# Self attention's prologue in a decoder layer: weights spread on chip, another order of the first steps

## The chip, the cores and the metric

The kernel runs on all 8 cores of one Trainium2 chip. Each core computes 4 of the 32 sequences by itself and exchanges nothing with the others. The metric is the device time of the slowest core in microseconds. Each core has TensorE (matrix products), VectorE, ScalarE and GpSimd (POOL) as engines of calculation, and SyncE (SP), which issues most of the loads. Engines run their own instruction lists and meet by semaphores.

## What is computed

One decoder layer, of which only the first two parts bear on the change (the third, a mixture of 8 experts with a gate and a shared expert, follows at the end):

```python
q = einsum('btc,hdc->bthd', x, Wq)          # 16 heads of 8, x is [32, 56, 128]
k = einsum('btc,gdc->btgd', x, Wk)          # 4 groups, each used by 4 heads
v = einsum('btc,gdc->btgd', x, Wv)
p = softmax(where(causal, q @ k.T * 8**-0.5, -inf))
x = layernorm(x + (p @ v) @ Wp.T + bp)
# cross attention: 8 heads of 64 over a context of 1500 rows of 96
x = layernorm(x + softmax((x @ Wq2) @ (ctx @ Wk2).T * 64**-0.5) @ (ctx @ Wv2) @ Wo + bo)
x = layernorm(x + experts(x))
```

## The kernel before, in words

**Order.** The function `schedule` (L61 to L157) writes one long list of items such as ("S1", 0, 2). Every engine walks the same list and does its own part of each item that it knows; so moving an item moves it on all engines. Within an engine the list is the order of execution; an instruction that waits holds up all that stand behind it. SyncE walks it too: at an item "ct", "v" or "w" it issues the load that refills the buffer just used.

**Self attention, in pairs.** Two sequences (2 x 56 = 112 rows) make a pair p; there are two pairs a core. S0k and S0q project keys, values and queries (TensorE), with weights padded so that each head of 8 values stands three times in a group of 32 rows: once as the rounded value, twice for the remainder's products. ScalarE writes the rounded parts `k_hi` and `q_hm` (L731, L720), VectorE the rest (`k_s`, L870; `q_s`, L862). S1 (four items a pair) multiplies to find each row's maximum, which VectorE reduces (L877); S2 transposes these and VectorE adds them into the queries (L883). S3 (four) makes scores again, each with its exp on ScalarE (L738); S4 (L511) multiplies by values; ScalarE copies the result to `m_pl`; O transposes and VectorE divides; S5 to S8 are the output projection, the first norm (`stats1` and `x1`, with rstd from POOL) and the queries of the cross attention (`xq_hi` and `xq_lo`). The masks for S1 and S3 are cast by ScalarE from `cst` (item `masks`). TensorE's results of these items go through two lanes of two PSUM banks each.

**Products.** `prod_qk` and `prod_vo` multiply the cross attention's weights with each other once, in quarters (L595, L606); `qk_out` and `vo_out` copy them out in halves.

**Cross attention.** For each sequence n TensorE computes 12 "maxima" items (L616, 112 x 500 scores each, two alternating banks), VectorE reduces each (L924), and after the twelfth it writes `negm` (L927), which TensorE turns into a row of the queries (`mrow`, L560) and ScalarE copies. Only then can the scores of sequence n start (`scores`, 12 steps of three matmuls, L637 to L639). Exps, remainders `p_lo` and sums run with them, and in the same steps the maxima of sequence n + 1 are placed by the table `paces`. The maxima of sequence 0 stand in the prologue; the table `between` puts the second pair's self attention and splits of weights, keys ("ct") and values ("v") between them.

**Fills.** `fill` (L704) multiplies a zeroed buffer into a PSUM bank that nobody reads: 8 at the start, 5 after S0q and the masks, 1, 2, 2 and 3 later.

**Loads at the start.** ScalarE's queue issues `sw` in two pieces: the keys', values' and sign columns (163 columns, semaphore `swk_ld`), then the padded query weights (512 columns, `sw_ld`). SyncE's queue issues `xt`, `cst`, the weights of `prod_qk` (`wqk`), three key chunks, and more.

Of the kernel before, what the change touches and what calls it, by code (L numbers as in the profile page):

```python
# [18 lines left out]
PT = 2 * T  # L19
# [37 lines left out]
SW_COLS = Q_COLS + SG * 32 + SG * SD + 3  # L57
# [3 lines left out]
def schedule():  # L61
# [12 lines left out]
    def groups(name, p, *gs):  # L74
# [23 lines left out]
    paces = {0: (0, 1, 1, 1, 1, 2, 2, 2, 2), 1: (0, 1, 2, 1, 2, 1, 2, 1, 2), 2: (1, 1, 2, 1, 2, 1, 2, 1, 1)}  # L98
# [82 lines left out]
def bass_decoder_layer(nc, x_t, x_n, ctx_n, ctx_t, s_w, s_wp_t, s_bias, x_wqk, x_wvo, gate_w, w_all, consts, out):  # L181
    with ExitStack() as ctx:
# [15 lines left out]
        def sems(names):  # L198
# [76 lines left out]
        wt = two("wt", [PT, EX])  # L275
        silu_s = p_s[:, :, :].rearrange("p g n -> p (g n)")
# [16 lines left out]
        xt_ld, sw_ld, swk_ld, cst_ld, wqk_ld, wvo_ld, swp_ld, bias_ld, gw_ld, xn_ld, v_ld = sems(  # L293
            "xt_ld sw_ld swk_ld cst_ld wqk_ld wvo_ld swp_ld bias_ld gw_ld xn_ld v_ld")
# [150 lines left out]
        def _(pe):  # L445
# [270 lines left out]
        def _(act):  # L716
# [85 lines left out]
            def masks(item):  # L802
                act.wait_ge(cst_ld, 16)
                copy(ident_b[:, :], ident[:, 0:PT]).then_inc(masks_set, 1)
                for m in range(2):
                    copy(mask_b[:, m, :, :], over(cst[0:PT, None, 128 + m * PT:128 + (m + 1) * PT], [PT, SJ, PT]))\
                        .then_inc(masks_set, 1)
                copy(ident_r[:, :], ident[0:PT, 0:PT]).then_inc(masks_set, 1)
# [43 lines left out]
        def _(dve):  # L852
# [7 lines left out]
            def S0q(item, p):  # L860
# [4 lines left out]
            def S0k(item, p):  # L865
# [166 lines left out]
            stages = {"S0q": S0q, "S0k": S0k, "S1": S1, "S2": S2, "O": O, "S6": S6, "stats1": stats1, "x1": x1,  # L1032
# [3 lines left out]
            dve.wait_ge(swk_ld, 16)  # L1036
# [144 lines left out]
```

## Time and profile before

| | |
|---|---|
| median of 3 runs | 156.55 us (155.64 to 157.27) |
| the profiled execution's own time | 157.02 us |
| its span, on the slowest core (7) | 155.2 us |
| spans of the 8 cores | 151.6 to 155.2 us |
| busy: PE, DVE, ACT, POOL | 137.7, 105.8, 90.5, 66.7 us |

The span runs from a core's first instruction to its last; the profiled execution's own time is 1.8 us longer than that of core 7. PE is TensorE's matmuls, PEld its weight loads, DVE is VectorE, ACT ScalarE, POOL GpSimd; an engine's name with a q is its queue. Matmuls are pipelined, so a row's duration is longer than the distance to the next one.

### The profile page before, as it was taken

How to read it: one execution, taken by the hardware profiler on the slowest of the kernel's cores; microseconds unless marked ns; L12 is line 12 of the kernel's file. 1: busy time of each engine (PE TensorE's matmuls, PEld its weight loads, DVE VectorE, ACT ScalarE, POOL GpSimd, SP SyncE). 2: the span in 40 equal slices, each digit the busy share in tenths (PEclk: the TensorE clock that was granted, in tenths of full speed). 3: DMA queues.
4: the chain of work that ended last, by engine and by line, in shares of the span. 5: the costliest groups of instructions: out<-in, count | busy, mean ns of one | idle time of the engine just before them, and what ended most of it. 6: DMA issues, size and time to landing. Idle time of an engine off the chain costs nothing.

```text
span 155.2 us, 2209 instructions; the slowest of 8 cores (151.6 to 155.2 us)
## 1 busy us (share of the span) xinstructions
PE 137.7 (89%) x735; PEld 104.9 (68%) x735; DVE 105.8 (68%) x224; ACT 90.5 (58%) x161; POOL 66.7 (43%) x73
## 2 busy tenths in 40 slices
PE   6499998999797999988989999997999978999960
PEld 2365655763475878866868788886887857868840
DVE  0316516599379893699896989387658597698542
ACT  3041663487299459785969768867578523444420
POOL 8904407146879635837376493435440001401001
PEclk9999999999999999999999999999999999999997
DMA  4999832004565330413340002200000000000000
GB/s 82 203 241 197 193 144 72 0 0 104 152 175 176 106 87 12 108 43 99 105 151 0 0 0 65 87 0 0 0 0 0 4 0 2 0 2 4 15 0 15
DMA packets 4819, 10.26 MB, mean 66 GB/s; under 512 B 676, under 2 KB 2900, under 8 KB 4808
## 3 DMA queue, kind: packets, MB, share of 16 engines
q1 hardware_dynamic: 4520, 9.78, 24.3%
q10 hardware_dynamic: 288, 0.35, 1.1%
q8 instruction: 6, 0.10, 0.3%
q14 instruction: 5, 0.04, 0.1%
HBM read 10.01 MB, written 0.11 MB: 65 GB/s over the span
## 4 chain that ended last, share of the span: by engine, by line
PE 60%; DVE 23%; DMA 4%; issue 4%; POOL 3%; ACT 3%; POOLq 0%; ACTq 0%; DVEq 0%
DVE mx L924 6%; PE ps_a L616 6%; PE ps_u L652 5%; PE ps_u L654 5%; PE ps_u L653 5%; DVE p_lo L932 4%; DMA sw<-in_s_w 4%; PE ps_b L637 4%; PE ps_b L638 4%; PE ps_b L639 4%; DVE r_ln L947 3%; PE ps_b L695 2%; PE ps_a L670 2%; PE ps_a L672 2%; PE ps_a L671 2%
## 5 line engine op out<-in xcount | busy, mean ns | idle before, releaser
L924 DVE TENSOR_REDUCE mx<-ps_a 112x1 f32<-112x500 f32 x48 | 30.8, 670 | 8.4 <-PE ps_a L616 8.2
L932 DVE TENSOR_TENSOR p_lo<-p_whole,p_hi 125x896 fp32r<-125x896 f32 x24 | 31.0, 1295 | 5.2 <-ACT p_whole L818 5.2
L816 ACT ACTIVATE p_hi<-ps_b 125x896 fp32r<-125x896 f32 x24 | 22.1, 920 | 18.6 <-PE ps_b L639 18.4
L818 ACT ACTIVATE p_whole<-ps_b 125x896 f32<-125x896 f32 x24 | 21.9, 913 | 0.0
L1080 POOL TENSOR_TENSOR ct_lo<-ct_raw,ct_hi 96x500 fp32r<-96x500 f32 x12 | 15.8, 1322 | 9.6 <-ACT ct_hi L720 9.6
L616 PE MATMUL ps_a<-ct_hi,xq_hi 96*112 96x500 f32 x48 | 18.5, 413 | 1.6 <-DVE mx L924 1.4
L652 PE MATMUL ps_u<-p_hi,v_hi 125*97 125x448 f32 x48 | 18.3, 382 | 0.7 <-DVE p_lo L932 0.7
L1086 POOL TENSOR_TENSOR v_lo<-v_raw,v_hi 125x384 fp32r<-125x384 f32 x12 | 13.1, 1096 | 12.4 <-ACT v_hi L720 12.4
L637 PE MATMUL ps_b<-xq_hi,ct_hi 97*125 97x448 f32 x48 | 17.9, 373 | 0.0
L638 PE MATMUL ps_b<-xq_lo,ct_hi 96*125 96x448 f32 x48 | 17.7, 368 | 0.0
L654 PE MATMUL ps_u<-p_hi,v_lo 125*96 125x448 f32 x48 | 17.6, 366 | 0.0
L653 PE MATMUL ps_u<-p_lo,v_hi 125*97 125x448 f32 x48 | 17.5, 365 | 0.0
L639 PE MATMUL ps_b<-xq_hi,ct_lo 96*125 96x448 f32 x48 | 17.5, 365 | 0.0
L1060 POOL TENSOR_TENSOR rstd<-mv,eps 112x1 f32<-112x1 f32 x6 | 3.0, 497 | 32.2 <-DVE mv L902 32.2
L1092 POOL TENSOR_TENSOR gu_lo<-w_raw,gu_hi 128x768 fp32r<-128x768 f32 x6 | 11.2, 1863 | 12.9 <-ACT gu_hi L720 12.8
L831 ACT ACTIVATE p_s<-ps_a 112x256 f32<-112x256 f32 x18 | 6.9, 385 | 12.9 <-PE ps_a L672 12.8
L616 PEld LDWEIGHTS ps_a<-ct_hi,xq_hi 96*112 96x112 f32 x48 | 8.2, 174 | 6.7 <-issue 5.5
L1092 POOL TENSOR_TENSOR wd_hl<-w_raw,wd_hl 128x768 fp32r<-128x768 f32 x3 | 7.8, 2608 | 7.7 <-ACT wd_hl L720 7.7
L695 PE MATMUL ps_b<-wd_hl,v_hi 128*112 128x256 f32 x36 | 10.4, 341 | 0.4 <-DVE v_lo L1018 0.4
L637 PEld LDWEIGHTS ps_b<-xq_hi,ct_hi 97*125 97x125 f32 x48 | 8.9, 186 | 2.7 <-ACT xq_hi L720 0.5
L1013 DVE SCALAR_TENSOR_TENSOR ct_raw<-ps_a,wt,p_s 112x256 f32<-112x256 f32 x16 | 7.7, 482 | 4.2 <-ACT p_s L831 3.9
L638 PEld LDWEIGHTS ps_b<-xq_lo,ct_hi 96*125 96x125 f32 x48 | 9.0, 188 | 1.0
(216 smaller groups left out, 286.4 us busy)
## 6 DMA issues: line engine op xcount, KB each, us to landing
w_raw<-in_w_all SPq DMA_DIRECT2D x9, 384.0 KB, 4.0
ct_raw<-in_ctx_t SPq DMA_DIRECT2D x12, 187.5 KB, 6.1
v_raw<-in_ctx_n SPq DMA_DIRECT2D x4, 562.5 KB
p_whole<-in_x_wqk SPq DMA_DIRECT2D x1, 448.0 KB, 8.3
p_whole<-in_x_wvo SPq DMA_DIRECT2D x1, 448.0 KB, 9.7
sw<-in_s_w ACTq DMA_DIRECT2D x1, 256.0 KB, 6.6
cst<-in_consts SPq DMA_DIRECT2D x1, 180.0 KB, 6.8
xt<-in_x_t SPq DMA_DIRECT2D x1, 112.0 KB, 3.2
```

The lines of the kernel that those rows point to most:

```text
L616: mm(ps_a[k % 2][0:PT, 0:CHUNK], xq_hi[0:CX, n, r * PT:(r + 1) * PT], ct_hi[0:CX, s, chunk * CHUNK:(chunk + 1) * CHUNK], start=True, stop= ...
L637: mm(dst, ct_hi[:, s, keys], xq_hi[:, n, :], start=True, stop=False)
L638: mm(dst, ct_hi[0:CX, s, keys], xq_lo[:, n, :], start=False, stop=False)
L639: ins = mm(dst, ct_lo[:, s, keys], xq_hi[0:CX, n, :], start=False, stop=True)
L652: mm(ps_u[0:CX + 1, 0:XR], v_hi[0:KT, s, t, :], hi, start=(t == 0), stop=False, skip_group_check=True)
L653: mm(ps_u[0:CX + 1, 0:XR], v_hi[0:KT, s, t, :], lo, start=False, stop=False, skip_group_check=True)
L654: ins = mm(ps_u[0:CX, 0:XR], v_lo[0:KT, s, t, :], hi, start=False, stop=(t == NT - 1), skip_group_check=True)
L816: act_f(p_hi[use % 3][0:KT, :, :], src, ACT.Exp, scale=X_SCALE)
L818: act_f(p_raw[use % 2][0:KT, :, :], src, ACT.Exp, scale=X_SCALE).then_inc(exp_raw, 1)
L924: reduce(mx[:, r, chunk:chunk + 1], ps_a[k % 2][0:PT, 0:CHUNK], AX.X, ALU.max).then_inc(a_max, 1)
L932: tt(p_lo[use % 3][0:KT, :, :], p_raw[use % 2][0:KT, :, :], bits(p_hi[use % 3][0:KT, :, :]), ALU.subtract).then_inc(plo_set, 1)
L1092: ptt(lo, w_source(i), bits(hi), ALU.subtract).then_inc(w_pool, 1)
```

## The change

The query weights are loaded once, unpadded (128 columns), in one transfer with the rest of `sw` (291 columns in all, 145.5 KB). POOL zeroes a buffer `wq_all`, which lies in `p_s` and is later overwritten by the exps, and ScalarE copies the weights into it three times. In the schedule both pairs' S0k and S0q come first on TensorE; VectorE's part of them becomes items of their own (`k_low`, `q_low`), of which the second pair's stand behind S2; the masks are cast in two halves around `q_hm`. Products move into other gaps, S3 of pair 0 runs in one piece, S1 of pair 1 starts earlier, and the split of values of sequence 0 stands behind S7. In the maxima single fills are added after the items 2, 5, 6, 8, 9 and 10, two quarters of `prod_vo` move in there, and the first three maxima of sequence 1 move out of the score steps, two to before `mrow` and one behind it.

```diff
-SW_COLS = Q_COLS + SG * 32 + SG * SD + 3
+SW_COLS = C + SG * 32 + SG * SD + 3
...
-    add(("fill", 8, 0), ("S0k", 0), ("S0q", 0), ("masks",), ("fill", 5, 0), ("S1", 0, 0), ("S1", 0, 1), ("fill", 1, 0),
-        ("S1", 0, 2), ("S1", 0, 3), ("ct", 0, 0), ("prod_qk", 0), ("prod_qk", 1), ("qk_out", 0), ("S2", 0), ("ct", 0, 1),
-        ("S0k", 1), ("S3", 0, 0), ("S3", 0, 1), ("prod_qk", 2), ("S3", 0, 2), ("prod_qk", 3), ("S3", 0, 3), ("S0q", 1))
+    add(("fill", 9, 0), ("S0k", 0), ("k_low", 0), ("masks", 0), ("S0q", 0), ("q_low", 0), ("masks", 1), ("S0k", 1),
+        ("S0q", 1), ("S1", 0, 0), ("S1", 0, 1), ("prod_qk", 0), ("S1", 0, 2), ("S1", 0, 3), ("ct", 0, 0), ("prod_qk", 1),
+        ("qk_out", 0), ("S2", 0), ("k_low", 1), ("q_low", 1), ("prod_qk", 2), ("ct", 0, 1))
+    groups("S3", 0, 0, 1, 2, 3)
+    add(("S1", 1, 0))
     groups("S4", 0, 0, 1, 2, 3)
-    add(("qk_out", 1), ("ct", 0, 2), ("fill", 2, 0), ("O", 0), ("S1", 1, 0), ("S5", 0), ("v", 0, 0), ("S6", 0),
-        ("stats1", 0), ("S1", 1, 1), ("prod_vo", 0), ("prod_vo", 1), ("vo_out", 0), ("prod_vo", 2), ("prod_vo", 3),
-        ("x1", 0), ("S7", 0), ("vo_out", 1), ("S1", 1, 2), ("S1", 1, 3), ("S8", 0, 0), ("S2", 1), ("max", 0, 0), ("max", 0, 1),
-        ("S8", 0, 1), ("w", 0))
-
-    between = {2: [("S3", 1, 0)], 3: [("S3", 1, 1), ("xq_lo", 0, 0)], 4: [("v", 0, 1), ("S3", 1, 2)],
-               5: [("S3", 1, 3), ("xq_lo", 0, 1)], 6: [("v", 0, 2)], 7: [("S4", 1, 0), ("S4", 1, 1), ("S4", 1, 2), ("S4", 1, 3)],
-               8: [("w", 1)], 9: [("O", 1), ("ct", 1, 0)], 10: [("ct", 1, 1)], 11: [("fill", 2, 2)]}
+    add(("prod_qk", 3), ("qk_out", 1), ("O", 0), ("ct", 0, 2), ("S1", 1, 1), ("S5", 0), ("S1", 1, 2), ("S6", 0),
+        ("stats1", 0), ("S1", 1, 3), ("prod_vo", 0), ("prod_vo", 1), ("vo_out", 0), ("x1", 0), ("S2", 1), ("S7", 0),
+        ("v", 0, 0), ("S8", 0, 0), ("S3", 1, 0), ("max", 0, 0), ("max", 0, 1), ("S8", 0, 1), ("w", 0))
+
+    between = {3: [("S3", 1, 1), ("xq_lo", 0, 0)], 4: [("v", 0, 1), ("S3", 1, 2)],
+               5: [("S3", 1, 3), ("xq_lo", 0, 1)], 6: [("v", 0, 2), ("prod_vo", 2)],
+               7: [("S4", 1, 0), ("S4", 1, 1), ("S4", 1, 2), ("S4", 1, 3)], 8: [("ct", 1, 0), ("prod_vo", 3), ("vo_out", 1)],
+               9: [("O", 1), ("w", 1)], 10: [("ct", 1, 1)], 11: [("max", 1, 0), ("max", 1, 1)]}
     for k in range(2, MAXES):
         add(("max", 0, k), *between.get(k, ()))
-    add(("mrow", 0), ("fill", 3, 2))
+        if k in (2, 5, 6, 8, 9, 10):
+            add(("fill", 1, 1))
+    add(("mrow", 0), ("max", 1, 2), ("fill", 2, 2))
...
-    paces = {0: (0, 1, 1, 1, 1, 2, 2, 2, 2), 1: (0, 1, 2, 1, 2, 1, 2, 1, 2), 2: (1, 1, 2, 1, 2, 1, 2, 1, 1)}
+    ahead = 3
+    paces = {0: (0, 0, 1, 1, 1, 1, 1, 1, 1, 2), 1: (0, 1, 2, 1, 2, 1, 2, 1, 2), 2: (1, 1, 2, 1, 2, 1, 2, 1, 1)}
...
-                first, count = sum(paces[n][:t]), sum(paces[n][t:t + 1])
+                first, count = sum(paces[n][:t]) + (0 if n else ahead), sum(paces[n][t:t + 1])
...
+        wq_all = p_s[:, :, :].rearrange("p g n -> p (g n)")[:, 0:Q_COLS]
+        wq_pad = wq_all.rearrange("c (j m) -> c j m", j=SJ)
...
             def S0q(item, p):
-                    pe.wait_ge(sw_ld, 16)
+                    pe.wait_ge(wq_set, 3)
...
             def fill(item, count, stage):
-                    pe.wait_ge(vo_set, 2)
+                    pe.wait_ge(vo_set, stage)
...
-            act.dma_start(sw[:, Q_COLS:], s_w[:, Q_COLS:]).then_inc(swk_ld, 16)
-            act.dma_start(sw[:, 0:Q_COLS], s_w[:, 0:Q_COLS]).then_inc(sw_ld, 16)
+            act.dma_start(sw[:, :], s_w).then_inc(sw_ld, 16)
             act.wait_ge(warm_set, 1)
             act_f(table[:, :], warm[:, 0:1], ACT.Exp)
-            act.wait_ge(swk_ld, 16)
+            act.wait_ge(sw_ld, 16)
+            act.wait_ge(wq_zero, 1)
+            for r in range(3):
+                copy(wq_all.rearrange("c (m d) -> c m d", d=32)[:, :, r * SD:(r + 1) * SD],
+                     sw[:, 0:C].rearrange("c (m d) -> c m d", d=SD)).then_inc(wq_set, 1)
...
             def maxima(item, n, k):
+                if k == 0:
+                    wait(dve, negm_set, n)
...
             fill(warm[:, :], 0.0).then_inc(warm_set, 1)
+            fill(wq_all, 0.0).then_inc(wq_zero, 1)
```

## Rows read from the trace of the kernel before

**Rows 1.** The cores: span and mean granted clock of each core.
```profile
core 6: 151.7 us, clock 0.989
core 7: 155.2 us, clock 0.994
```
**Rows 2.** Instructions of L927, core 7 then core 6: durations ns, first and last start us.
```profile
L927 DVE TENSOR_REDUCE negm<-mx x4: 165/166/166, 40.0 to 95.8; 112x4 fp32r<-112x12 f32 x4
...
L927 DVE TENSOR_REDUCE negm<-mx x4: 165/166/166, 36.4 to 92.2; 112x4 fp32r<-112x12 f32 x4
```
**Rows 3.** DMA of core 7: GB/s in 40 slices; issues, KB each, us from issue to landing.
```profile
GB/s 82 203 241 197 193 144 72 0 0 104 152 175 176 106 87 12 108 43 99 105 151 0 0 0 65 87 0 0 0 0 0 4 0 2 0 2 4 15 0 15
...
p_whole<-in_x_wqk SPq DMA_DIRECT2D x1, 448.0 KB, 8.3
...
sw<-in_s_w ACTq DMA_DIRECT2D x1, 256.0 KB, 6.6
cst<-in_consts SPq DMA_DIRECT2D x1, 180.0 KB, 6.8
...
sw<-in_s_w ACTq DMA_DIRECT2D x1, 81.5 KB, 3.0
```
**Rows 4.** DMA issues of core 6.
```profile
sw<-in_s_w ACTq DMA_DIRECT2D x1, 256.0 KB, 4.2
```
**Rows 5.** Timeline of core 7 to 13 us: start, duration, engine, line, tiles, idle before.
```profile
1.32 3.59 PE L704 MATMUL ps_a<-wd_hl 128*128 128x512 bf16 x8 [1.32 <-POOL wd_hl L1045]
...
4.70 0.61 PE L474 MATMUL side<-xt,sw 128*128 128x112 f32 x2
...
6.16 1.35 DVE L870 SCALAR_TENSOR_TENSOR k_s<-k_hi,sw,side 32x112 fp32r<-32x112 f32 x4 [6.16 <-ACT k_hi L731]
...
7.80 2.05 PE L464 MATMUL ps_u<-xt,sw 128*128 128x112 f32 x8 [2.25 <-DMA sw<-in_s_w]
...
10.33 0.29 ACT L720 ACTIVATE ident_b<-cst 128x112 bf16<-128x112 f32 x1
10.46 0.68 DVE L862 SCALAR_TENSOR_TENSOR q_s<-q_hm,sw,ps_u 128x448 fp32r<-128x448 f32 x1 [2.75 <-ACT q_hm L720]
...
11.78 0.58 PE L482 MATMUL side<-mask_b,ident_b 112*112 112x448 bf16 x1
```
**Rows 6.** Timeline of core 6 to 13 us.
```profile
5.37 1.15 PE L464 MATMUL ps_u<-xt,sw 128*128 128x112 f32 x8
...
8.32 0.40 PE L482 MATMUL side<-mask_b,ident_b 112*112 112x448 bf16 x1 [0.72 <-DVE q_s L862]
...
12.40 0.62 DVE L883 TENSOR_TENSOR q_hm<-side,q_s 128x448 fp32r<-128x448 f32 x1 [0.96 <-PE side L493]
```
**Rows 7.** Timeline of core 7, 16 to 26 us: S2 to S6 of pair 0.
```profile
16.41 0.62 DVE L883 TENSOR_TENSOR q_hm<-side,q_s 128x448 fp32r<-128x448 f32 x1 [0.97 <-PE side L493]
...
18.00 0.68 PE L595 MATMUL ps_b<-p_whole 64*128 64x96 f32 x4
...
20.39 0.54 ACT L738 ACTIVATE p_s<-side 112x448 f32<-112x448 f32 x1 [0.60 <-PE side L503]
...
21.16 0.96 PE L511 MATMUL ps_a<-p_s,v_s 112*32 112x448 f32 x8
...
25.41 0.30 DVE L897 TENSOR_TENSOR ps_u<-ps_u,x_rows 112x128 f32<-112x128 f32 x1 [0.76 <-PE ps_u L536]
```
**Rows 8.** Core 7: the maxima to 41.5 us by line, then timeline rows of 30 to 55.
```profile
L924 DVE TENSOR_REDUCE mx<-ps_a 112x1 f32<-112x500 f32 x12 | 7.6, 669 | 0.3 <-PE ps_a L616 0.2
...
30.23 0.70 PE L616 MATMUL ps_a<-ct_hi,xq_hi 96*112 96x500 f32 x2
...
41.50 0.46 PE L637 MATMUL ps_b<-xq_hi,ct_hi 97*125 97x448 f32 x1
...
47.90 0.29 PE L541 MATMUL side<-cst,x_ln 112*128 112x112 f32 x1 [0.94 <-DVE x_ln L906]
...
54.78 0.80 PE L616 MATMUL ps_a<-ct_hi,xq_hi 96*112 96x500 f32 x2
```

More of the change, by code:

```diff
@@ L212, in bass_decoder_layer @@
         sw = sb("sw", [128, SW_COLS])
-        wq_pad = sw[:, 0:Q_COLS].rearrange("c (j m) -> c j m", j=SJ)
-        wk_pad = sw[:, Q_COLS:Q_COLS + 128]
-        wv = sw[:, Q_COLS + 128:SW_COLS - 3]
+        wk_pad = sw[:, C:C + 128]
+        wv = sw[:, C + 128:SW_COLS - 3]
         q_part, k_part, k_ones = (sw[:, SW_COLS - 3 + n:SW_COLS - 2 + n] for n in range(3))
@@ L291, in bass_decoder_layer @@
         y_banks = (ps_b[0][0:PT, 1, 0:2 * C], ps_b[1][0:PT, 0, 0:2 * C])
-        xt_ld, sw_ld, swk_ld, cst_ld, wqk_ld, wvo_ld, swp_ld, bias_ld, gw_ld, xn_ld, v_ld = sems(
-            "xt_ld sw_ld swk_ld cst_ld wqk_ld wvo_ld swp_ld bias_ld gw_ld xn_ld v_ld")
+        xt_ld, sw_ld, wq_zero, wq_set, cst_ld, wqk_ld, wvo_ld, swp_ld, bias_ld, gw_ld, xn_ld, v_ld = sems(
+            "xt_ld sw_ld wq_zero wq_set cst_ld wqk_ld wvo_ld swp_ld bias_ld gw_ld xn_ld v_ld")
         ct_ld = [sem(f"ct_ld{c}") for c in range(CHUNKS)]
@@ L472, in S0k @@
                     pe.wait_ge(xt_ld, 16)
-                    pe.wait_ge(swk_ld, 16)
+                    pe.wait_ge(sw_ld, 16)
                 mm(bank[:, 0:PT], wk_pad, x, start=True, stop=True)
@@ L701, in fill @@
                 if stage:
-                    pe.wait_ge(vo_set, 2)
+                    pe.wait_ge(vo_set, stage)
                 for _ in range(count):
-                    mm(ps_b[0][:, 1, :] if stage else ps_a[0][:, :], warm[:, 0:128], warm[:, :], start=True, stop=True)
+                    mm(ps_b[0][:, stage - 1, :] if stage else ps_a[0][:, :], warm[:, 0:128], warm[:, :], start=True, stop=True)
             stages = {"S0q": S0q, "S0k": S0k, "S1": S1, "S2": S2, "S3": S3, "S4": S4, "O": O, "S5": S5, "S6": S6, "S7": S7,
@@ L800, in split_w, with masks @@
                     copy(gw_hl[0][:, :], gw[:, :]).then_inc(gw_hi_set, 1)
[L802 to L808, printed above, removed]
+            def masks(item, m):
+                if m == 0:
+                    act.wait_ge(cst_ld, 16)
+                    copy(ident_b[:, :], ident[:, 0:PT]).then_inc(masks_set, 1)
+                copy(mask_b[:, m, :, :], over(cst[0:PT, None, 128 + m * PT:128 + (m + 1) * PT], [PT, SJ, PT]))\
+                    .then_inc(masks_set, 1)
+                if m:
+                    copy(ident_r[:, :], ident[0:PT, 0:PT]).then_inc(masks_set, 1)
             def exp(item, n, u):
@@ L858, in free, with q_low @@
                 return lane_free[turn(item)[0]]
-            def S0q(item, p):
+            def q_low(item, p):
+                item = ("S0q", p)
                 dve.wait_ge(q_hi_set, p + 1)
@@ L863, in S0q, with k_low @@
                     .then_inc(free(item), 1)
-            def S0k(item, p):
+            def k_low(item, p):
+                item = ("S0k", p)
                 bank = bank_of(item)
@@ L1030, in put @@
                 normalized(norm(("out", p)), p, xn[:, p, :], r_ln[p][:, :], out_set)
-            stages = {"S0q": S0q, "S0k": S0k, "S1": S1, "S2": S2, "O": O, "S6": S6, "stats1": stats1, "x1": x1,
+            stages = {"q_low": q_low, "k_low": k_low, "S1": S1, "S2": S2, "O": O, "S6": S6, "stats1": stats1, "x1": x1,
                       "xq_lo": rest_of_queries, "max": maxima, "lo": probs_lo, "Y": Y, "stats2": stats2,
@@ L1035, in _ @@
                       "split": split_hid, "out": last, "put": put}
-            dve.wait_ge(swk_ld, 16)
+            dve.wait_ge(sw_ld, 16)
             dve.wait_ge(filled, FILLS)
@@ L1120, in self_weights @@
 def self_weights(wq, wk, wv):
-    q = np.zeros((C, SJ, SG, 32), np.float32)
+    q = wq.reshape(SG, SJ, SD, C).transpose(3, 1, 0, 2)
     k = np.zeros((C, SG, 32), np.float32)
-    heads = wq.reshape(SG, SJ, SD, C).transpose(3, 1, 0, 2)
     keys = wk.transpose(2, 0, 1)
     for r in range(3):
-        q[:, :, :, r * SD:(r + 1) * SD] = heads
         k[:, :, r * SD:(r + 1) * SD] = keys
```

## The prediction

> **What bounds the kernel now.** I read the cores first, then one instruction that ends the prologue on each core, then the DMA issues, then the timelines of the slowest and a quick core side by side. The cores differ by 3.5 us at the same work [rows 1]. The fourth reduction of the maxima (`negm`, L927) shows where the difference arises: the first one stands at 40.0 on core 7 and at 36.4 on core 6, the last ones 55.8 later on both [rows 2], and the span ends 115.2 and 115.3 us after the first. So the end is the first `negm` plus 115.2, and everything before it lies on the path. Core 7 loses its time at the very start: the second part of `sw` (256 KB, issued at 1.16) lands 6.6 us later [rows 3], against 4.2 on core 6 [rows 4]. S0q therefore starts at 7.80 on core 7 and at 5.37 on core 6, and S1 at 11.78 against 8.32 [rows 5, 6].
>
> The array's level matters too. The granted clock is 1.00 in nearly every stretch, but the eight fills from 1.32 are 0.43 us apart for 512 columns, the lower level (1.2 GHz). On core 6, without a pause, S0q takes 1.15; on core 7, after 2.25 us without a matmul, 2.05 [rows 5, 6]. From S1 to the addition of S2 core 7 needs 4.63 us and core 6 4.08. In the maxima stage VectorE is the bound: 12 reductions are 7.6 us with 0.3 us of idle ahead of them in all [rows 8], and two `xq_lo` and one `O` fill the rest of the time from the first maximum (30.23) to `negm`.
>
> A 1% difference (1.6 us) is what a measurement of this kernel tells from no change. The sum is made against the profiled execution (157.0, span 155.2); the median is 0.5 lower, and since the change narrows the spread of the cores I take no more off.
>
> **The first load and the spreading.** `sw` shrinks from 337.5 KB to 145.5 KB in one transfer. By [rows 3] 81.5 KB land at 0.74 + 3.0 = 3.7 and all 337.5 at 7.75, so 145.5 KB lie between: a straight line gives 4.7. Bounds: 3.7 (as small as the first part) and 7.75 (nothing won). ScalarE then makes three copies of 128 x 128; the nearest is the 0.29 of `ident_b` [rows 5], so 0.9 in all, to 5.65 (bounds 0.6 and 1.1). POOL's new 128 x 512 zeroing runs in the first 2 us, ahead of other memsets which S0k needs only after the fills; nothing. A ninth fill puts S0k at 5.13 instead of 4.70, and S0q 0.67 later at 5.80, when the spreading is done. Even at 2.05 S0q ends by 7.85.
>
> ScalarE now has `k_hi` at about 6.1, then the first half of the masks, then `q_hm`. The masks wait for `cst`, which landed at 8.0 [rows 3]; q_hm, k_hi(1) and all else on ScalarE queue behind that wait. Core 7's two landings, 7.75 and 8.0, lie side by side, and 192 KB less at the 200 GB/s or so of this stretch [rows 3] is 1.0 us: `cst` at 7.0. `ident_b` and one mask take 0.8, to 7.8; q_hm starts at 7.9, takes 0.54 (as the exp of the same 448 columns in [rows 7]), `q_low` 0.68, and S1 starts at 9.25. VectorE is not later: k_low from 6.6 takes 1.35 and a copy 0.19. Bounds for S1: 8.75 (early `cst`, the upper level by S0q) and 10.2 (`cst` still at 8.0). That is **-2.5** on core 7. On core 6 it is +0.4, so the cores close up. The Trainium skill (DMA: Bandwidth & Descriptors, "Issuing engines are not separate DMA queues") says transfers of different issuing engines interleave on the same 16 DMA engines; by that rule `cst` gains from the shorter `sw`, and without it the sum would be 0.95 higher, the second rival. No row here separates the two. `wqk` landed at 9.98 and is now wanted one S1 earlier, at about 10.0; it gains the same 1.0, and at worst costs a few tenths.
>
> **S1 to S2.** Between S0q and S1, where five fills stood, PE has the second pair's S0k and S0q (as on core 6, 1.15 for S0q and less for S0k), about what ScalarE and VectorE need in that time. If PE reaches the upper level as on core 6, the stage costs 4.08 instead of 4.63. One product now fills the wait between S1 1 and 2 (costing 0.1 at the third), and S2 has only 0.5 of products ahead instead of 1.1: 0.15 more. **-0.7** (bounds 0 and -0.9).
>
> **S2 to S4.** From S2's addition (16.41) to S4 (21.16) were 4.75 us [rows 7]. Two half products (0.6 each) and the second S0q (0.9 of PE time) stood between the four S3. New: S3 0 starts at +0.68, its exp at +1.31; four exps of 0.54 with two PSUM banks end at +3.5; on VectorE `k_low` and `q_low` of pair 1 end at +2.9, S1(1,0) goes through at +2.95 to +3.35, S4 starts at +3.4. **-1.35** (bounds -0.7 and -1.6). What bounds next is ScalarE's exps. The product moved behind S4 lies in the wait for `m_pl`, as two fills did.
>
> **First norm.** A third S1 reduction now stands on VectorE ahead of S6's addition, which started at 25.41 [rows 7]; the 0.6 of it run up to 0.25 past that. The value split moves off ScalarE and POOL until after S7; it stood just ahead of POOL's share of the norm. **+0.2** (bounds -0.3 and +0.5). S7 to the first maximum stays: the split of 0.5 fits under S8, as `vo_out` did.
>
> **Maxima.** VectorE's work to `negm` is the same. PE gets six fills (0.21 each) and two product quarters (0.95), less one S3, two S2-sized pieces and the old products: about 8.3 us of issue in 9.8. VectorE waits where PE puts more than 0.63 between two maxima: after the seventh as before (S4, 0.93), now also after the eighth and the tenth, 0.3 and 0.2. **+0.4** (bounds 0 and +1.5). Vo_out(1), w(1) and two key splits end on ScalarE ahead of the row copy of `mrow`; ScalarE has slack there, and the exp of S3 moved ahead of the maxima pays for Vo_out; SP's loads keep their order but for one key load a step earlier, with far-off users.
>
> **After negm.** Three maxima of sequence 1 run in the 1.5 us between `negm` (40.0) and the first scores (41.50), where VectorE had nothing; the PE part is 0.2 after mrow, with one fill less: +0.05. In the first 12 score steps PE has three maxima less (0.66) and never two in one step but the last; such pairs took 0.63 to 0.80 instead of 0.44 [rows 8]. One maximum and its wait lie before S7 of pair 1 (47.90), which VectorE and POOL's norm set, and win nothing. That leaves 0.45 + 1.1; against it the last pair now stands one step nearer `mrow`, where PE may wait 0.4. **-1.0** net (bounds -0.2 and -1.8). The other three sequences and the experts are unchanged.
>
> Sum: -2.5 - 0.7 - 1.35 + 0.2 + 0.4 - 1.0 = -4.95, and 157.0 - 5.0 = **152.0 us**. The first `negm` should stand at 36.1 on the slowest core, and the end 114.2 later.
>
> **Rivals.** (1) *Loads better than the line, scores stage at its bound*: S1 at 8.8, the scores stage -1.6: 151.0 or below, 150.6 as its middle. For it: on core 6 S0q came right behind S0k, without a wait for `sw` [rows 6]. Chance 0.12. (2) *ScalarE waits for `cst`*: landing still at 8.0, S1 at 10.2: 153.0. For it: `cst` was the later of the two. Chance 0.13. (3) *PE bounds the maxima*: the fills and products come in the wrong slots, +1.2 more, and mrow's wait eats the scores gain, +1.0: 154.2. Against it: PE catches up within one reduction. Chance 0.10. (4) *The change does not do what it says*: `sw` lands at 7.7 all the same, S0k waits with it, spreading adds 0.9, S1 at 12.6: +3.4 on the sum, 155.4. Against it: the 3.0 of the small part [rows 3]. Chance 0.05. (5) *Slower: the array stays at 1.2 GHz*. The fills behind S0q are gone; if PE's pauses before and between the S1 bring it down and it remains so through the maxima, PE's 8.3 us there become 16.6 against VectorE's 9.4 (+6.8), and 15 us of earlier work stretch as S1 did, 0.55 in 4.1 (+2.0): 152.0 + 0.6 + 8.8 = about 161. It is slower than before only if the low level reaches into the maxima stage; ending before it costs up to 2.6. For it: core 7 dropped a level behind a pause of 2.25. Against it: core 6 kept the upper level through the 0.72 of idle ahead of S1, and went on as fast [rows 6]. [...] Chance 0.05.
>
> **Numbers.** The forecast has 0.55, its own range 151.0 to 153.2. Range for 8 in 10: 150.4 to 154.5, from the middle of rival 1 to just beyond rival 3. Faster by over 1% (below 155.0): 0.55 + 0.12 + 0.13 + 0.10 = 0.90. Within 1%: 0.05 (rival 4). Slower: 0.05 (rival 5).
>
> **What the profile after would show.** `sw` landed before 5.2 on all cores and S0q at 5.8 to 6.1; no idle ScalarE ahead of `ident_b` longer than the end of S0q (else rival 2); S1 at 8.7 to 9.4 on every core, the cores' first `negm` within 1 us; S4 3.4 us behind S2's addition; 10.2 us from first maximum to `negm`; fills 0.21 apart in the maxima (else rival 5); the last `negm` 54.8 behind the first instead of 55.8. The forecast is wrong if S1 starts after 10.3 on the slowest core, or if what is won ahead of `negm` is lost behind it.

## The result and the profile after

The changed kernel takes 154.86 us in the median of four executions (154.74 to 154.95) against 156.47 of the kernel before beside it: a ratio of 0.9876, 95% interval 0.9829 to 0.9922. It is faster by 1.6 us. The forecast was 152.0, with a range up to 154.5, so the direction held and two thirds of the gain are missing. Repeated on another chip (experiment e0 below) it was 154.51 against 157.08, 0.9821 (0.9782 to 0.9860). A few executions in the experiments were slow as a whole (one each of e3 and e4, two of e6, four of e7); they count in the medians and ranges below, and are left out where executions are compared one by one.

The cores of the profiled execution (154.87 us), the view of [rows 1]: span and mean granted clock.

```profile
core 3: 153.1 us, clock 0.981
...
core 6: 153.0 us, clock 0.981
core 7: 151.2 us, clock 0.989
```

The 3.5 us that core 7 stood behind core 6 are gone, but two other cores, 3 and 6, now stand 1 to 2 us behind the rest, and their clock is the lowest. Core 3 ends last; its start answers to [rows 3, 5, 6] (DMA issues: KB, us to landing; timeline: start, duration, engine, line, idle before).

```profile
cst<-in_consts SPq DMA_DIRECT2D x1, 180.0 KB, 3.4
sw<-in_s_w ACTq DMA_DIRECT2D x1, 145.5 KB, 3.2
```
```profile
3.93 0.71 ACT L726 ACTIVATE p_s<-sw 128x128 f32<-128x128 f32 x3 [1.27 <-DMA sw<-in_s_w]
...
5.79 1.82 PE L470 MATMUL ps_u<-xt,p_s 128*128 128x112 f32 x8
...
8.96 0.40 PE L488 MATMUL side<-mask_b,ident_b 112*112 112x448 bf16 x1
...
12.98 0.62 DVE L895 TENSOR_TENSOR q_hm<-side,q_s 128x448 fp32r<-128x448 f32 x1 [0.69 <-PE side L499]
...
16.37 1.13 PE L517 MATMUL ps_a<-p_s,v_s 112*32 112x448 f32 x8
```

The single load lands at 3.9 and the spreading takes 0.7. S0q starts at 5.79 and S1 at 8.96. S2's addition follows 4.02 later and S4 3.39 behind that. On this core all of it is within 0.3 us of the forecast. Over the eight cores S1 stands between 8.07 and 8.96, where it was between 8.3 and 11.8: on cores 0, 2, 4 and 7 S0q takes 1.12 instead of 1.40 to 1.82 and S1 is at 8.07 to 8.20, earlier than the forecast's 8.7 to 9.4. What follows is not as forecast. The reductions to `negm`, core 3 and then core 7, as in [rows 2]:

```profile
L941 DVE TENSOR_REDUCE negm<-mx x4: 166/166/166, 37.5 to 93.6; 112x4 fp32r<-112x12 f32 x4
...
L941 DVE TENSOR_REDUCE negm<-mx x4: 166/166/166, 35.6 to 91.7; 112x4 fp32r<-112x12 f32 x4
```

The first stands at 37.5 on the slowest core, not at 36.1, and the last 56.1 behind it, not 54.8. Three places account for that.

**The clock in the first norm.** Stretches of 2 us of core 3, and below them two of the same stretches of core 1 (PE busy, PEld, DVE, ACT, POOL with counts; granted clock; DMA share; GB/s).

```profile
22.00:24.00 2.00, 1.11 (x8) 0.61 (x6) 1.18 (x3) 1.05 (x3) 1.02 (x2) 1.00 0.44 147
24.00:26.00 2.00, 2.00 (x10) 1.50 (x10) 0.00 (x0) 0.77 (x2) 0.93 (x1) 0.58 0.10 38
26.00:28.00 2.00, 2.00 (x10) 1.73 (x10) 1.18 (x2) 0.54 (x1) 0.00 (x0) 0.57 0.00 0
...
22.00:24.00 2.00, 1.11 (x8) 0.74 (x8) 1.05 (x3) 1.17 (x3) 0.96 (x2) 1.00 0.41 132
24.00:26.00 2.00, 1.77 (x13) 1.27 (x13) 0.04 (x1) 1.07 (x3) 0.93 (x1) 1.00 0.11 34
```

While S6 and the norm run on VectorE and POOL, TensorE has little to do on every core (busy 1.10 to 1.22 of the 2 us from 22). On cores 3 and 6 the clock then goes to the lower level, 1.2 GHz, for nearly 4 us. On cores 1, 4 and 5 it does not, with the same 1.10 to 1.11 ahead, so the thin stretch alone does not decide it. On core 3 the first maximum starts at 26.0, on the six cores without the fall at 24.8 to 25.6, and `negm` comes 11.5 us behind it instead of 10.85. Cores 1 and 5, whose S1 stands within 0.12 us of core 3's, have `negm` at 36.3 against 37.5: the fall costs 1.2 us.

**The maxima stage.** VectorE of core 7, without a fall: its waits for PE behind the first maximum, and `negm` (compare [rows 8], where 0.3 of idle was all). The first row is two reductions with a gap of 0.18 between them.

```profile
30.05 1.43 DVE L938 TENSOR_REDUCE mx<-ps_a 112x1 f32<-112x500 f32 x2
32.10 0.68 DVE L938 TENSOR_REDUCE mx<-ps_a 112x1 f32<-112x500 f32 x1 [0.61 <-PE ps_a L622]
33.26 0.68 DVE L938 TENSOR_REDUCE mx<-ps_a 112x1 f32<-112x500 f32 x1 [0.48 <-PE ps_a L622]
...
35.63 0.17 DVE L941 TENSOR_REDUCE negm<-mx 112x4 fp32r<-112x12 f32 x1
```

The first maximum starts at 24.80, so the stage takes 10.83 against 9.8 before. TensorE does this meanwhile (same core: start, duration, engine, line, tiles):

```profile
29.54 0.67 PE L612 MATMUL ps_b<-p_whole 64*96 64x128 f32 x4
30.14 0.39 PE L710 MATMUL ps_b<-wd_hl 128*128 128x512 bf16 x1
30.18 0.58 PE L622 MATMUL ps_a<-ct_hi,xq_hi 96*112 96x500 f32 x1
30.70 0.96 PE L517 MATMUL ps_b<-p_s,v_s 112*32 112x448 f32 x8
31.58 0.48 PE L622 MATMUL ps_a<-ct_hi,xq_hi 96*112 96x500 f32 x1
31.99 0.67 PE L612 MATMUL ps_b<-p_whole 64*96 64x128 f32 x4
32.60 0.39 PE L710 MATMUL ps_b<-wd_hl 128*128 128x512 bf16 x1
32.64 0.58 PE L622 MATMUL ps_a<-ct_hi,xq_hi 96*112 96x500 f32 x1
```

A product quarter (L612, 0.6) with a fill, then S4 (0.9), then the other quarter (0.6) with a fill stand between four successive maxima. Each puts more than the 0.63 of one reduction there, one behind the other, so PE does not catch up in between. Gap and waits are 0.18, 0.61 and 0.48, ahead of the items 7, 8 and 9 (counted from 0, as in the schedule).

**The row copy of the second sequence.** Core 3 again, 52 to 57 us: VectorE, then PE.

```profile
52.31 0.61 DVE L930 TENSOR_TENSOR xq_lo<-side,xq_hi 96x448 fp32r<-96x448 f32 x1
52.84 1.36 DVE L946 TENSOR_TENSOR p_lo<-p_whole,p_hi 125x896 fp32r<-125x896 f32 x1
54.13 1.25 DVE L938 TENSOR_REDUCE mx<-ps_a 112x1 f32<-112x500 f32 x2
55.41 0.17 DVE L941 TENSOR_REDUCE negm<-mx 112x4 fp32r<-112x12 f32 x1
```
```profile
54.23 0.36 PE L645 MATMUL ps_b<-xq_hi,ct_lo 96*125 96x448 f32 x1
...
55.72 0.52 PE L566 MATMUL side<-ident_r,negm 112*97 112x112 f32 x4 [1.13 <-DVE negm L941]
```

The pace of the maxima among the first 12 score steps ends in a pair at the step just ahead of `mrow`. VectorE has `xq_lo`, a `p_lo` of 1.36, both maxima and `negm` to do there, and TensorE stands still for 1.13 us.

### The profile page after: what moved, and what is told of

The parts are those of the page before. It is cut to its first block, busy times and chain, and to the rows that moved or that the text cites. A ratio compares the mean times of both kernels' runs of the same rounds, so it can differ in the third digit from the quotient of the medians.

```text
span 153.1 us, 2207 instructions; the slowest of 8 cores (151.2 to 153.1 us)
## 1 busy us (share of the span) xinstructions
PE 136.6 (89%) x731; PEld 105.0 (69%) x731; DVE 106.2 (69%) x224; ACT 91.2 (60%) x164; POOL 68.7 (45%) x74
## 4 chain that ended last, share of the span: by engine, by line
PE 61%; DVE 26%; issue 4%; POOL 4%; ACT 2%; POOLq 0%; DVEq 0%
DVE mx L938 7%; PE ps_a L622 6%; DVE p_lo L946 5%; PE ps_u L658 5%; PE ps_u L659 5%; PE ps_u L660 5%; PE ps_b L644 4%; PE ps_b L643 4%; PE ps_b L645 4%; DVE r_ln L961 3%; PE ps_a L710 3%; PE ps_b L701 2%; PE ps_a L676 2%; PE ps_a L678 2%; PE ps_a L677 2%
## 5 line engine op out<-in xcount | busy, mean ns | idle before, releaser
L622 PE MATMUL ps_a<-ct_hi,xq_hi 96*112 96x500 f32 x48 | 19.8, 437 | 2.3 <-DVE mx L938 2.0
L658 PE MATMUL ps_u<-p_hi,v_hi 125*97 125x448 f32 x48 | 18.2, 380 | 0.7 <-DVE p_lo L946 0.7
L1095 POOL TENSOR_TENSOR ct_lo<-ct_raw,ct_hi 96x500 fp32r<-96x500 f32 x12 | 16.7, 1396 | 4.2 <-ACT ct_hi L726 4.2
L1107 POOL TENSOR_TENSOR gu_lo<-w_raw,gu_hi 128x768 fp32r<-128x768 f32 x6 | 12.0, 1992 | 11.7 <-ACT gu_hi L726 11.7
## 6 DMA issues: line engine op xcount, KB each, us to landing
sw<-in_s_w ACTq DMA_DIRECT2D x1, 145.5 KB, 3.2
```

The lines of the kernel that those rows point to most:

```text
L622: mm(ps_a[k % 2][0:PT, 0:CHUNK], xq_hi[0:CX, n, r * PT:(r + 1) * PT], ct_hi[0:CX, s, chunk * CHUNK:(chunk + 1) * CHUNK], start=True, stop= ...
L658: mm(ps_u[0:CX + 1, 0:XR], v_hi[0:KT, s, t, :], hi, start=(t == 0), stop=False, skip_group_check=True)
L1107: ptt(lo, w_source(i), bits(hi), ALU.subtract).then_inc(w_pool, 1)
```

## The experiments

Ratios are to the kernel before, run beside them on the same chip. There were three chips: one for e0 to e3, one for e4 to e7 (157.08 on both) and one for e8 and e9 (156.85). Each execution lists clock and span of every core; an execution "with a fallen core" is one whose slowest core has a mean clock of 0.985 or less. Of 51 executions of the kernel before in these comparisons, 23 have one (median 156.6); in the other 28 the slowest core is at 0.992 or more and takes no less (157.1), so it is late for another reason. Two medians can differ only because one kernel had more executions with a fallen core, so below executions are also compared like with like: without one, and with one.

**e0, the changed kernel again.** 

> The changed kernel again, as the base of its neighbours: 154.7 to 155.0. Theory 1 (clock): in every execution one or two cores fall to the lower level between 24 and 28 us, behind the thin stretch of the first norm, and stand 1.2 us behind the rest; they set the time. Rival (the late core is late for another reason, such as its loads): the longest core shows no stretch with a granted clock under 1.

154.51 (153.75 to 155.09), 0.9821. The six executions fall into two groups: 153.75, 153.93 and 154.06, and 154.96, 155.01 and 155.09. The second group has a fallen core, the first does not. A fall was expected in every execution and came in half of them. In the profiled one cores 2 and 6 fall, in 24 to 28 us, and stand last. So the clock costs 1.1 us where it happens, and without it the kernel is still 1.9 above the forecast.

**e1, an even pace.**

```
-    paces = {0: (0, 0, 1, 1, 1, 1, 1, 1, 1, 2), 1: ...
+    paces = {0: (1, 1, 1, 1, 1, 1, 1, 1, 1), 1: ...
```

> The nine maxima of sequence 1 that remain in the score steps come one a step in steps 0 to 8, instead of from step 2 on with two in step 9. Theory 2 (the change's table puts the twelfth maximum one step before mrow, and PE waits 1.13 us there for negm): the wait goes, mrow of sequence 1 comes 17.1 to 17.3 us behind the first negm instead of 18.2, and the time falls by 0.8 to 1.1, to 153.9. Rival (the later stage is bound by VectorE or ScalarE anyway and returns to its old end): the wait shrinks but the last negm stays 56.0 behind the first, and the time stays within 0.2 of 154.9.

152.99 (152.32 to 153.65), 0.9740 (0.9702 to 0.9779). Core 7, `negm`, and PE ahead of `mrow`:

```profile
L941 DVE TENSOR_REDUCE negm<-mx x4: 166/166/166, 36.3 to 91.0; 112x4 fp32r<-112x12 f32 x4
```
```profile
52.96 0.36 PE L645 MATMUL ps_b<-xq_hi,ct_lo 96*125 96x448 f32 x1
53.16 0.47 PE L566 MATMUL side<-ident_r,negm 112*97 112x112 f32 x4
```

PE goes into `mrow` without a wait, 16.9 us behind the first `negm` instead of 18.2, and first to last is 54.7. That is the size that the prediction had for this stage (54.8), and 1.5 us of the time, more than the 0.8 to 1.1 expected of the experiment. Three of the six executions have a fallen core, as in e0; like with like the gain is 1.4 without one and 1.5 with one. The wait was made by the pace alone.

**e2, TensorE kept busy in the first norm.**

```
-    ("vo_out", 0), ("x1", 0), ("S2", 1), ("S7", 0),
+    ("vo_out", 0), ("fill", 1, 0), ("x1", 0), ("S2", 1), ("fill", 2, 0), ("S7", 0),
```

> Three fills more in the wait of the first norm (one behind the second quarter of prod_vo, two between S2 of pair 1 and S7). Theory 1 (the array falls a level because that stretch holds too little PE work): granted clock 1.00 from 20 to 30 us on all cores, the longest core at 152.2 instead of 153.1, time 153.9. Rival (the fall comes from elsewhere, or the fills delay S7): a core still falls, or all cores get 0.2 longer; time 154.8 or more.

153.75 (153.66 to 155.46), 0.9820 (0.9772 to 0.9869). Core 3:

```profile
22.00:24.00 2.00, 1.55 (x11) 0.82 (x9) 1.20 (x3) 1.02 (x3) 1.04 (x3) 1.00 0.34 117
24.00:26.00 2.00, 1.77 (x12) 1.31 (x13) 0.00 (x0) 1.22 (x3) 0.93 (x1) 1.00 0.00 0
```

Every core keeps 1.00 from 20 to 30 us and the longest span is 152.0. Four of the six executions are at 153.7, the level of e0 without a fallen core, but two are at 155.3 and 155.5 with one, so the mean gain over e0 (0.2 us) is below what six executions can tell. The fills took the fall out of the profiled execution; that they make it rarer in all of them is not shown by this run alone.

**e3, the value products back in the wait of the first norm.**

```
-    ("vo_out", 0), ("x1", 0), ("S2", 1), ("S7", 0), ("v", 0, 0), ...
+    ("vo_out", 0), ("prod_vo", 2), ("prod_vo", 3), ("x1", 0), ("S2", 1), ("S7", 0), ("vo_out", 1), ("v", 0, 0), ...
...
-    6: [("v", 0, 2), ("prod_vo", 2)], ... 8: [("ct", 1, 0), ("prod_vo", 3), ("vo_out", 1)],
+    6: [("v", 0, 2)], ... 8: [("ct", 1, 0)],
```

> The second half of prod_vo and its copy stand again in the wait of the first norm, not between the maxima; the six single fills stay. Theory 1: as the real work is back, no core falls (-0.9 to -1.2). Theory 3 (PE's work between two maxima exceeds VectorE's 0.65 and makes VectorE wait): the time from the first maximum to negm falls from 10.9 by 0.3 to 0.5. Together 153.4 to 153.7. If neither holds, 154.9; if only the clock, 153.8.

152.84, 0.9742 (0.9697 to 0.9788); 153.4 to 153.7 was expected. Core 6, VectorE:

```profile
32.55 1.26 DVE L938 TENSOR_REDUCE mx<-ps_a 112x1 f32<-112x500 f32 x2 [0.23 <-PE ps_a L622]
...
35.51 0.17 DVE L941 TENSOR_REDUCE negm<-mx 112x4 fp32r<-112x12 f32 x1
```

From the first maximum (25.83) to `negm` are 9.68 us, 1.15 less than after the change (0.3 to 0.5 was expected), and one wait of 0.23 is left of the two. Of the five executions compared only one, at 154.32, has a fallen core; the others are at 152.7 to 152.9, against 153.9 of e0 without one. So the gain of 1.1 is that of the maxima stage. The edit also fills the first norm: PE is busy at least 1.55 instead of 1.11 of the 2 us from 22, and no core of the profiled execution falls. One of five against three of six is too few to show that falls got rarer. All runs together do: with the first norm as changed, 14 of 22 executions have a fallen core (the first comparison, e0, e1, e8), with more work in it 5 of 23 (e2, e3, e5, e9).

**e4, the changed kernel without the six single fills among the maxima.**

```
-        if k in (2, 5, 6, 8, 9, 10):
-            add(("fill", 1, 1))
```

> The changed kernel without its six single fills between the maxima; the two quarters of prod_vo stay there. If the fills share in VectorE's waits (my sum had them in PE's 8.3 us), first maximum to negm falls from 10.85 by 0.4 to 0.6 and the time by as much. Rival (they run in PE's own waits and cost nothing; the product quarters alone, with the copy behind them, are the 1.17 that putting them back won): the stage stays within 0.15 of 10.85. If the fills hold the clock up, cores fall to the lower level between the maxima and the time rises above 155.

156.12 (155.20 to 159.19), 0.9953 (0.9919 to 0.9987): slower than with them by 1.6, on a chip where the kernel before takes the same. The stage itself gets shorter by 0.28 (10.55 on core 1), which lies between the two sizes expected. Core 4, behind it:

```profile
34.00:36.00 2.00, 1.33 (x5) 0.78 (x5) 1.93 (x4) 0.24 (x1) 2.00 (x2) 0.74 0.45 130
36.00:38.00 2.00, 2.00 (x9) 1.33 (x8) 1.42 (x3) 0.54 (x1) 0.82 (x1) 0.50 0.83 196
38.00:40.00 2.00, 2.00 (x8) 1.67 (x7) 0.00 (x0) 0.65 (x2) 0.00 (x0) 0.50 0.91 262
```
```profile
L939 DVE TENSOR_REDUCE negm<-mx x4: 165/166/166, 35.2 to 93.9; 112x4 fp32r<-112x12 f32 x4
```

Four of the eight cores (1, 2, 4 and 6) fall to the lower level at the end of the maxima stage and go through the first scores at it, so first to last `negm` becomes 58.7 on this core. Cores 0 and 3 fall in 24 to 28 us. All ten executions have a fallen core, in the changed kernel with its fills (first comparison and e0) seven of ten; without the fills at least four cores of eight have a mean clock of 0.985 or less in each, with them one or two at most in e0. The fills earn their 0.28.

**e5, e1 and e3 together.** 

> Both repairs together: the second half of prod_vo back in the wait of the first norm, and the nine maxima of sequence 1 one a step in steps 0 to 8. If the two losses are in different places they add: 9.7 from first maximum to negm, last negm 54.7 behind the first, longest core 149.8, time 151.4 to 151.6 (ratio 0.965 to 0.967). Rival (what one wins the other had already won): 152.4 or more.

151.59 (151.40 to 152.99), 0.9676 (0.9641 to 0.9711). The gains of 1.5 and 1.7 come to 2.9 together, so the two losses are in different places. Four executions are at 151.4 to 151.7 and two at 152.8 and 153.0. In the profiled one core 4 fell and core 5 did not:

```profile
34.00:36.00 2.00, 1.23 (x7) 0.76 (x6) 1.93 (x5) 0.26 (x1) 2.00 (x2) 1.00 0.31 127
36.00:38.00 2.00, 1.85 (x8) 1.32 (x7) 1.44 (x3) 0.54 (x1) 1.33 (x2) 0.70 0.66 197
38.00:40.00 2.00, 2.00 (x7) 1.63 (x7) 0.68 (x1) 0.99 (x2) 0.08 (x1) 0.50 0.91 280
...
34.00:36.00 2.00, 1.24 (x7) 0.66 (x7) 1.93 (x5) 0.37 (x1) 2.00 (x2) 1.00 0.28 108
36.00:38.00 2.00, 1.86 (x12) 1.35 (x11) 1.55 (x3) 0.54 (x1) 1.44 (x2) 1.00 0.68 198
```

The first three lines are core 4's (span 151.2), the last two core 5's (149.6). The busy time ahead of the fall is the same, 1.23 and 1.24, and 1.21 to 1.24 on the other six, which did not fall either.

**e6, the load and the spreading alone, in the kernel before.**

```
-            act.dma_start(sw[:, Q_COLS:], s_w[:, Q_COLS:]).then_inc(swk_ld, 16)
-            act.dma_start(sw[:, 0:Q_COLS], s_w[:, 0:Q_COLS]).then_inc(sw_ld, 16)
+            act.dma_start(sw[:, :], s_w).then_inc(sw_ld, 16)
...
+            for r in range(3):
+                copy(wq_all.rearrange("c (m d) -> c m d", d=32)[:, :, r * SD:(r + 1) * SD],
+                     sw[:, 0:C].rearrange("c (m d) -> c m d", d=SD)).then_inc(wq_set, 1)
```

> The kernel before with the first part of the change alone: one transfer of 145.5 KB, zeroing by POOL and three copies by ScalarE (into a buffer of its own, since the old order still reads it after the first exps). Order and fills as before. By my sum S1 comes at 8.6 to 9.2 on every core instead of 8.3 to 11.8, first negm at 36.4 to 36.9, cores within 0.7 of each other, time 153.2 to 154.0. Rival (the early load is only paid for by the new order, as cst or the copies come in the way): S1 after 10 on the slowest core, time 155.5 or more.

155.71 (154.37 to 158.85), 0.9896 (0.9863 to 0.9929), 1.4 us; 153.2 to 154.0 was expected. S1 starts at 7.88 to 8.74 on all cores and the spans lie between 151.7 and 153.9. The longest is core 2's, though its S1 is the first of all:

```profile
24.00:26.00 2.00, 1.19 (x5) 1.00 (x5) 0.41 (x1) 0.73 (x2) 0.68 (x2) 0.70 0.10 37
26.00:28.00 2.00, 2.00 (x10) 1.85 (x10) 1.25 (x2) 0.02 (x1) 0.00 (x0) 0.50 0.03 8
```

Its clock fell in 24 to 28 us as on core 3 above: the order of before can have the fall too. Of the eight executions compared three have no fallen core, at 154.37 to 154.56, and five do, at 155.6 to 156.1. Without a fall the part gains 2.6 us, about the term forecast; a fall takes 1.2 of it back, and came more often than not.

In the kernel before, late loads and falls are not separate. In its profiled execution the two cores with the lowest mean clock, 3 and 5, fell at 6 to 12 us, behind their wait for `sw`, and not behind the first norm. Core 3 of the kernel before, S0q (1.15, as on core 6) and the stretch behind it:

```profile
6.62 1.15 PE L464 MATMUL ps_u<-xt,sw 128*128 128x112 f32 x8 [1.64 <-DMA sw<-in_s_w]
...
8.00:10.00 2.00, 2.00 (x7) 0.95 (x5) 0.68 (x1) 2.00 (x6) 0.00 (x0) 0.50 1.03 254
```

Over all its executions 44 cores took 155 us or more; 13 of them have a mean clock of 0.985 or less, much the same share as of all (101 of 408).

**e7, the new order with the padded weights loaded as before.** The edit is e6 the other way round, in the changed kernel.

> The changed kernel with the padded query weights loaded as before (81.5 and 256 KB), all of the order kept: the other half. If the load is what differs between cores, S0q again starts at 5.8 on quick cores and up to 7.8 on slow ones, the cores spread by 2 to 3 us again and S1 comes at 9.0 to 11.3; time 156 to 157.5, more than its base by 1.5 to 2.5. Rival (the new order hides a late load, as S1 waits for k_low and the masks anyway): within 0.5 of its base 154.5.

157.12 (155.20 to 159.28), 1.0014 (0.9981 to 1.0046). Without the slow executions the median is 156.63 of six. The order alone brings 0 to 0.4, which these executions cannot tell from nothing. Core 2:

```profile
6.51 2.05 PE L469 MATMUL ps_u<-xt,sw 128*128 128x112 f32 x8 [0.53 <-DMA sw<-in_s_w]
...
10.46 0.35 PE L487 MATMUL side<-mask_b,ident_b 112*112 112x448 bf16 x1
```
```profile
sw<-in_s_w ACTq DMA_DIRECT2D x1, 256.0 KB, 5.3
```

S1 stands at 8.45 to 10.46 on the eight cores, against 8.07 to 8.96 with the packed load. Cores 0 and 3 fall in 24 to 28 us here too. In the medians the two halves give 1.4 and 0 alone, and together 2.6 in e0 but 1.6 in the first comparison. Like with like, e0 is below e6 by 0.6 without a fallen core (153.9 and 154.5) and by 0.7 with one (155.0 and 155.7). So the order pays 0.6 to 0.7 on top of the load, of 2.45 forecast.

**e8, the changed kernel without the three maxima ahead** of the second sequence; its row copy has its fills and first pace of before.

```
-    add(("mrow", 0), ("max", 1, 2), ("fill", 2, 2))
+    add(("mrow", 0), ("fill", 3, 2))
...
-    ahead = 3
+    ahead = 0
```

> The changed kernel without the three maxima ahead: the old table of sequence 0, the old fills around mrow, all else changed. Theory 2 (the three ahead gain nothing because the table that came with them ends one step too late): the last negm stands 55.8 behind the first instead of 56.1, and the time is that of the base less 0.1 to 0.4 (154.1 to 154.5); the even table, by contrast, made the same three worth 1.1 to 1.3. Rival (the three ahead do gain as they stand and the stage behind them is what grew): 155.3 or more.

154.62 (153.41 to 154.70), 0.9832 (0.9789 to 0.9876): the same as with them (154.51), though four of the six executions have a fallen core. Like with like it is 0.3 to 0.4 less than e0 (153.4 and 153.7 without a fallen core, 154.6 to 154.7 with one), on a chip where the kernel before is 0.2 less. First to last `negm` is 55.8, as before the change. As they stood, the three maxima ahead brought nothing; with an even pace (e1) they bring 1.1 against this kernel, again like with like.

**e9, e5 with more fills**: single ones after the items 3, 4 and 11 too, three instead of one after item 10, three instead of two behind `mrow`.

```
-        if k in (2, 5, 6, 8, 9, 10):
-            add(("fill", 1, 1))
-    add(("mrow", 0), ("max", 1, 2), ("fill", 2, 2))
+        if k in (2, 3, 4, 5, 6, 8, 9, 10, 11):
+            add(("fill", 3 if k == 10 else 1, 1))
+    add(("mrow", 0), ("max", 1, 2), ("fill", 3, 2))
```

> Both repairs, and more fills where a core still fell in half of the executions, behind the tenth maximum: single fills also after 3, 4 and 11, three after 10, three behind mrow. Theory 1 (what is left of the spread is the level of one core after a thin stretch of PE, 34 to 36 us): no core under 1.00 from 20 to 42 us in the profile, and the executions at 152.9 become 151.5 like the others; median 151.4 to 151.7, all within 0.5. Rival (fills in PE's path cost what they save): 152 or more, first maximum to negm over 9.9.

151.66 (151.63 to 151.79), 0.9672 (0.9637 to 0.9706). The median is that of e5, the spread is gone: 0.16 over six executions instead of 1.6. Stretches of core 2, the slowest (149.9 us; the others 149.1 to 149.8):

```profile
34.00:36.00 2.00, 1.59 (x7) 0.70 (x5) 1.93 (x5) 0.27 (x1) 2.00 (x2) 1.00 0.26 76
36.00:38.00 2.00, 2.00 (x14) 1.46 (x12) 1.52 (x3) 0.54 (x1) 1.34 (x2) 1.00 0.75 190
```

PE is busy 1.59 where e5's fallen core had 1.23, and all cores keep 1.00 through 20 to 40 us. First to last `negm` is 54.9 to 55.0 instead of 54.7: the fills cost about 0.2 always and save 1.4 in the executions that would have a fall. Six executions without a fallen core against four of six in e5 are few, so that these fills did it is likely and not shown. A low mean clock does not always cost time either: in two of these executions a core at 0.979 and one at 0.981 are among the quickest (148.7 and 149.2). Against the kernel before this is 5.2 us.

## Why the prediction was wrong

The account of the profiled execution: 152.0 forecast, 154.9 measured. The missing 2.9 are the clock in the first norm (+1.2), the maxima stage (+0.65 beyond its term), the part after `negm` (+1.4), less 0.4 or so won ahead of the maxima. So three steps failed: the clock behind the first norm, which the sum left out, and two waits that it made too small.

- *Load and spreading, -2.5*: right in size. S1 at 8.96 on the slowest core, forecast 9.25. `sw` landed at 3.9 instead of 4.7 and `cst` at 4.6 (1.20 and 3.4) instead of 7.0; I took a straight line in the bytes where the shorter load won more. ScalarE never waited for `cst`, and rival 2 fell. `cst`, issued by SyncE, took 2.9 to 3.9 us over the cores where it had taken 4.3 to 6.8, though only ScalarE's transfer got shorter. That agrees with the Trainium skill (DMA: Bandwidth & Descriptors, "Issuing engines are not separate DMA queues"): transfers of different issuers share the DMA engines. The earlier `sw` did not turn into time on this core, as S0q waits for the fills and S0k. e6 gives 2.6 for this part in the executions without a fallen core and 1.4 in the median: what the median lacks is the clock, below.
- *S1 to S2, -0.7, and S2 to S4, -1.35*: right, with 4.02 and 3.39 us. Core 3 has S0q at 1.82, so PE did not reach the upper level as early as on cores 0, 2, 4 and 7 (1.12). That put its S1 0.8 to 0.9 behind theirs; from S1 on it ran at the upper level, as the term supposed.
- *First norm, +0.2*: the work was right (O to S7 4.99, forecast 5.08), and the clock was the step that failed. By moving two value products out of this wait I saw only that they cost nothing there. They also kept PE busy: [rows 7] stand in a stretch with 1.4 to 1.9 busy of 2 us, after the change it is 1.11. Rival 5 named the mechanism, but only for the start and the maxima; I priced "ending before" at up to 2.6 and gave all of it a chance of 0.05. It happened in every execution of the first comparison (slowest core at 0.980 or 0.981) and in half of e0's. It needs one core of eight, since the slowest counts. What I gave for rival 5 was also misread: core 7 did not drop a level behind its pause, as its fills and S0k were at the lower level already ([rows 5]: 0.61 for S0k, which takes 0.39 at the upper). The falls behind that wait are on cores 3 and 5 (e6). And I took the clock of one execution, whose last core was late and not fallen, for that of all.
- *Maxima, +0.4*: measured +1.05. I left the wait behind S4 (item 7) as before, where it was 0.23, and added 0.3 after item 8 and 0.2 after item 10, as though PE caught up between them. Measured were a gap of 0.18 after item 6, 0.61 after item 7, 0.48 after item 8 and none after item 10, since product quarter, S4 and product quarter follow one another. e3 removes the quarters from there and gives 1.15 back. The fills, which I would have suspected, cost only 0.28 (e4).
- *After `negm`, -1.0*: measured +0.3 between the first and last `negm` (56.1 against 55.8), and +0.1 from the last `negm` to the end. The term that was mis-sized is the 0.4 for PE's wait at `mrow`. I weighed the pair of maxima by what it costs PE, and not by VectorE's queue at that step: `xq_lo`, `p_lo` of 1.36, two maxima of 0.63 and `negm`. It was 1.13, and the even pace (e1) turns 56.1 into 54.7, the forecast 54.8. This and the maxima's waits are what rival 3 described: of the 1.2 it gave the first, 0.65 came, and of the 1.0 it gave the second, 1.4. What stood against it, that PE catches up within one reduction, is what failed. Its 154.2 is near e0's 153.9 without a fallen core; the 154.9 of the first comparison has the fall on top.

What stays open is why one core falls and another doesn't behind the same busy time (cores 3 and 1 of the changed kernel, cores 4 and 5 of e5). The traces show where a fall comes: behind a load wait of the start (the kernel before), behind the first norm where PE is busy 1.1 to 1.2 of 2 us, and behind the maxima. The Trainium skill (TensorE: Matmul & The Clock Gate, "Loop structure matters more than you think") tells matmuls that follow back to back, which stay warm, from matmuls with a long wait between, which run cold. The traces agree in that falls stand behind stretches with little TensorE work; but behind the first norm no long wait was needed, as the longest single wait of PE in 21 to 25 us on core 3 is 0.45 us. What decides in which execution and on which core a fall comes is not in these runs. e2 also leaves open whether fills in the norm alone make it rarer; the 5 of 23 against 14 of 22 above hold for fills and products together.

## What to carry to other kernels

Work that fills a wait has two uses, and moving it away loses both: look at what stood beside it, and at the granted clock behind the stretch that it leaves thin. Where two engines alternate, a step before a hand-over is costed by the whole queue of the engine that makes the hand-over, not by the mean pace; an even pace was worth 1.5 us in one line. On eight cores the time is that of the slowest, so a cost that strikes one core in ten (5 of 48 in e0) strikes half of the executions; a few tenths of fills that remove it are cheap, and the spread of executions shows it before the median does. For the same reason medians of such a kernel are to be compared like with like, with and without a fallen core: the order's 1.2 in the medians is 0.6 to 0.7 so.

## What was not expected of the hardware

- With the same program and the same busy time ahead (1.23 and 1.24 of 2 us) one core of e5 went to the lower clock level and its neighbour did not; in the changed kernel cores 3 and 6 did and 1, 4 and 5 did not, at 1.10 to 1.11. No single wait of PE on core 3 ahead of it was longer than 0.45 us. A fall in 24 to 28 us lasted nearly 4 us and cost 1.1 to 1.2 us of the kernel; behind the maxima one cost 1.4 (e5) and the longest lasted 7 us (e4).
- Single fills of 0.2 us strewn between the reductions were worth 1.6 us of the median (156.12 without, 154.51 with), though the stage that holds them got 0.28 longer.
- 145.5 KB landed in 2.7 to 3.6 us on all cores, where 256 KB beside 81.5 KB had taken 4.2 to 6.6 and differed by core; the 180 KB of `cst`, an unchanged transfer on another queue, had taken 4.3 to 6.8 and took 2.9 to 3.9.
